# Sharing the three corner blocks of each adjacency product with the next product

**Profile.** One profiled execution on the slowest core, in us unless ns is written; L12 is line 12 of the kernel. 1 busy time (PEld: TensorE's weight loads), 2 busy tenths in 40 slices (PEclk: granted clock), 3 DMA queues, 4 the chain that ended last, 5 costly groups with the idle time before them and its releaser, 6 DMA issues.

```text
span 1779.8 us, 19127 instructions
## 1 busy us (share of the span) xinstructions
PE 1754.0 (99%) x7664; PEld 1385.8 (78%) x7664; DVE 1181.2 (66%) x1186; ACT 892.3 (50%) x1112; POOL 0.2 (0%) x4
## 2 busy tenths in 40 slices
PE   6999999999999999999999999999999999999998
PEld 2567788888877888788878888788878888888886
DVE  4998989875574445454465446354497558889986
ACT  0223445745454345554464446454464446667775
POOL 0000000000000000000000000000000000000000
PEclk9999999999999999999999999999999999999999
DMA  9766456545575556465565557365566558998994
GB/s 361 315 228 239 171 221 252 219 153 203 190 282 189 190 183 260 171 226 197 191 237 213 199 204 282 133 244 191 206 244 236 213 193 321 369 365 341 392 388 158
DMA packets 66952, 425.79 MB, mean 239 GB/s; under 512 B 7984, under 2 KB 13872, under 8 KB 15920
## 3 DMA queue, kind: packets, MB, share of 16 engines
q1 hardware_dynamic: 59616, 421.55, 63.1%
q10 hardware_dynamic: 7248, 3.02, 0.6%
HBM read 422.45 MB, written 2.10 MB: 239 GB/s over the span
## 4 chain that ended last, share of the span: by engine, by line
PE 96%; DVE 2%; ACTq 1%; issue 0%; ACT 0%; DVEq 0%
PE ps_main L945 18%; PE ps_main L943 18%; PE ps_main L944 18%; PE ps_part L943 9%; PE ps_part L945 9%; PE ps_part L944 9%; PE ps_main L949 6%; PE ps_rows L954 4%; PE ps_h L991 2%; PE ps_h L996 2%; ACTq L710 1%; DVE acc L752 1%; PE ps_h L943 0%; PE ps_h L968 0%; PE ps_h L945 0%; PE ps_h L944 0%
## 5 line engine op out<-in xcount | busy, mean ns | idle before, releaser
L933 DVE TENSOR_TENSOR pool<-land,pool 128x2048 fp32r<-128x2048 f32 x362 | 823.8, 2288 | 409.7 <-ACT pool L642 368.1
L642 ACT CAST pool<-land 128x2048 fp32r<-128x2048 f32 x298 | 568.5, 1911 | 418.9 <-PE ps_part L945 268.2
L943 PE MATMUL ps_main<-pool,x_hi 128*128 128x512 f32 x1416 | 572.9, 405 | 0.0
L945 PE MATMUL ps_main<-pool,x_lo 128*128 128x512 f32 x1416 | 551.8, 390 | 0.0
L944 PE MATMUL ps_main<-pool,x_hi 128*128 128x512 f32 x1416 | 551.4, 389 | 0.0
L944 PEld LDWEIGHTS ps_main<-pool,x_hi 128*128 128x128 f32 x1416 | 266.0, 188 | 62.9 <-issue 10.6
L943 PEld LDWEIGHTS ps_main<-pool,x_hi 128*128 128x128 f32 x1416 | 266.0, 188 | 62.9 <-issue 10.3
L945 PEld LDWEIGHTS ps_main<-pool,x_lo 128*128 128x128 f32 x1416 | 265.8, 188 | 55.9
L943 PE MATMUL ps_part<-pool,x_hi 128*128 128x512 f32 x712 | 294.1, 413 | 0.7 <-DVE x_lo L884 0.7
L945 PE MATMUL ps_part<-pool,x_lo 128*128 128x512 f32 x712 | 277.7, 390 | 0.0
L944 PE MATMUL ps_part<-pool,x_hi 128*128 128x512 f32 x712 | 277.4, 390 | 0.0
(11 more groups left out here) (97 smaller groups left out, 740.9 us busy)
## 6 DMA issues: line engine op xcount, KB each, us to landing
land<-in_at SPq DMA_DIRECT2D x334, 1024.0 KB, 4.9
land<-in_a SPq DMA_DIRECT2D x64, 1024.0 KB, 6.6
x_res<-in_x SPq DMA_DIRECT2D x8, 256.0 KB, 13.7
out<-h ACTq DMA_DIRECT2D x8, 256.0 KB, 6.5
agg<-in_xt SPq DMA_DIRECT2D x4, 256.0 KB, 10.5
h<-in_xt SPq DMA_DIRECT2D x4, 256.0 KB, 6.9
w_uv_W<-in_uv_W ACTq DMA_DIRECT2D x3, 64.0 KB, 13.9
w_vu_W<-in_vu_W ACTq DMA_DIRECT2D x3, 64.0 KB, 16.8
```

The source lines that it names most:

```text
L642: nc.scalar.copy(pool[:, HI[v], :], loaded(v)).then_inc(act_groups, 1)
L933: nc.vector.tensor_tensor(pool[:, RAW[v], :], loaded(v), pool[:, HI[v], :].bitcast(F32), ALU.subtract).then_inc(lo_done, 1)
L943: nc.tensor.matmul(bank[:, :], tile(hi, jt), block_hi, start=t.first and j == 0, stop=False)
L945: return nc.tensor.matmul(bank[:, :], tile(lo, jt), block_hi, start=False, stop=t.final and j == GJ - 1)
```

**Timings so far.**

- time, median of 3 runs: 1782.43 us (1781.34 to 1782.44)
- profiled execution: time, span: 1781.62 us, 1779.8 us
- busy: TensorE, VectorE, ScalarE: 1754.0, 1181.2, 892.3 us
- mean TensorE clock granted: 0.996
- read from HBM: 422.45 MB

**Task.**

```python
x = ln(x + relu(inv_deg * ((a*adj + (1-a)*I) @ x) @ W.T + b))          # product 0
x = ln(x + x @ W_self + (adj @ x / max(rowsum, 1)) @ W_neigh)          # product 1
u, v = x, v0
for _ in range(3):                                                     # products 2 to 7, of which
    v = mlp(adj @ u, uv_W, uv_b)                                       # the last u is never used, so
    u = mlp(adj @ v, vu_W, vu_b)                                       # five products are needed: 2 to 6
x = ln(x + v)
x = ln(x + (adj / rowsum) @ x @ W_in + (adj.T / colsum) @ x @ W_out)   # products 7 and 8
```

**Patch.**

`corner` returns no cells for any product. The three corner blocks are now marked shared: their second turn goes into a part bank of the next product, and the next product does not load them (`left` in `cells_of` is empty). Rows r1 and r2 of products 2 to 7 so get a partial sum of one block and of two blocks, each with a spill. In `turn_ready`, a row whose partial sum has one block left (so also a row with one block in all) opens a part bank only when no other is open.

```diff
@@ corner(p)
     if not 1 <= p <= NPROD - 3:
         return []
     r0, r1, r2 = rows_of(p)[:3]
-    return [(r1, r0), (r2, r0), (r2, r1)]
+    return []
@@ Plan.turn_ready
         if part:
             if (q, w.row) in self.part_open:
                 return left > 1 or self.part_open[0] == (q, w.row)
-            return len(self.part_open) < 2
+            return len(self.part_open) < (2 if left > 1 else 1)
```

**After the run.** About level: a run takes 0.31% more time than it did.

| | before | after |
|---|---|---|
| time, median of 7 runs | 1781.97 us (1781.34 to 1783.93) | 1787.61 us (1786.82 to 1789.29) |
| ratio, 95% interval | | 1.0031 (1.0021 to 1.0042) |
| profiled execution's span | 1779.8 us | 1785.4 us |
| read from HBM | 422.45 MB | 403.57 MB |

A forecast was written before the change was run, and what follows sets the result against it. The prediction took TensorE to bound the kernel, busy for 1754.0 of 1779.8 us. It added 0 us for removed work and 2 x 2.72 = 5.4 us for products 1 and 6 to 1782.4 us: 1788 us, range 1780 to 1806 us.

The forecast's parts named there:

- Nothing gained from the work removed: Whole kernel: 18 loads, 18 casts and 18 subtractions out, 12 spills in, none of it on TensorE; 0 us gained.
- TensorE runs dry in product 6: Corner of product 6, which has a layer norm: TensorE out of work for about one turn, 2.72 us.
- TensorE runs dry in product 1: Corner of product 1, which has a layer norm: TensorE out of work for about one turn, 2.72 us.
- The MLP products lose nothing: Products 2 to 5, with short epilogues: five to six turns left, 14 to 16 us, should cover them; 0 us lost.

**Why the prediction was right in its sum, and wrong in two of its terms.**

**The main cause.** The kernel got 5.6 us slower (1781.97 to 1787.61 us) because the three corner blocks of a product keep six of the 13 buffers until the next product can use them. Casts and subtractions of later blocks then start late, and TensorE, which bounds the kernel, waits. Holding the buffers alone, with the blocks loaded again as before and no second turn (the 12 matmuls of a block for the next product), made the kernel 7.8 us slower, with the same new waits at the same places and one more. Below, the lag is the time by which TensorE falls behind the kernel before, corrected for work that changed its place.

**Nothing gained from the work removed: right.** The prediction gave 0 us for the 18 loads, casts and subtractions taken out. VectorE and ScalarE got 39 and 29 us of busy time back and HBM 19 MB of reads, and the end did not come earlier, since TensorE's 7664 matmuls stayed and the other engines had idle time already.

**TensorE runs dry in product 6: right, and the term was too small.** Forecast was a dry spell of one turn, 2.7 us, because too few turns are left to cover the epilogue of the first row; the lag there grows by 3.65 us. The wait itself is 2.62 us, nearly the forecast. Of turns, the prediction counted five to six between the end of the first row and the first use of its output; in the changed kernel there are four, and six before. But the wait ends with a late subtraction of the next block, not with that output. What was left out is the clock: behind the wait TensorE was granted half its clock, and seven steps between matmuls took 2.99 us instead of 1.59 us, 1.4 us more. On the other side a wait of 0.81 us at the same corner before is gone: 2.62 + 1.40 - 0.81 = 3.21 us. The trace has most of the other 0.44 us: 0.20 us in two steps at the edges of the slow stretch (0.29 and 0.37 us instead of 0.23), and 0.22 us in a late start at 1328.55 us, behind the low part of x, which was done at 1328.40 us. With product 6 alone sharing its corner the kernel was 3.6 us slower than before. The Trainium skill, in "TensorE: Matmul & The Clock Gate", section "HAM oscillation — how this bites in real kernels", tells of matmuls that start at the lower clock after TensorE had to wait for data. This trace agrees, at a granted clock of 0.51, but with a shorter wait than the 3 to 5 us of that section's example: here 2.62 us did it.

**TensorE runs dry in product 1: wrong.** The prediction put one turn, 2.7 us, on each of the two products that end in a layer norm at this place. Product 1 gained 0.4 us instead. Four turns, instead of five before, stand between the end of its first row and the first use of that row's output, and they cover it nearly as well: TensorE's wait for x is 0.76 us there, and the kernel before has one of 0.68 us a little later. What is gone is a wait of 0.20 us for VectorE (L837) in the kernel before, where a matmul had 0.60 us to the next start instead of 0.23:

```profile
346.31 0.40 PE L945 MATMUL ps_part<-pool,x_lo 128*128 128x512 f32 x1
346.91 1.13 PE L954 MATMUL ps_h<-w_W_self,h 128*128 128x128 f32 x8 [0.20 <-DVE pre L837]
```

The gain is as large in the kernel that only holds the buffers, and this wait is missing there too, so it is the new order of work and not the second turns that gave it. No run tried this step by itself.

**The MLP products lose nothing: wrong for three of four.** The prediction counted five to six turns that were left to cover their epilogue and found that enough. The count holds (six, eight before). Products 3, 4 and 5 lost 0.75 us each, 2.3 us in all, and product 2 nothing; why it does not is open. The failing step is that the count looked at TensorE's supply of turns alone. A late cast (1.90 us) and its subtraction (2.29 us) also stand in the queues of ScalarE and VectorE ahead of the epilogue's own small steps, and TensorE waits 0.46 us for one of those, which with the slow start behind it makes the 0.75 us. With the corner of product 6 loaded again, and so only the others shared, the kernel was 1.9 us slower than before. The Trainium skill, in "PSUM — Partial Sum Buffer", section "Engine vs sequencer instructions", states that the queues of ScalarE and VectorE are strict FIFO. The trace agrees: the high part of x is done at 931.09 us, but VectorE starts its low part at 932.84 us, as the subtraction that it began at 930.63 us ends (2.29 us).

**The sum came out by compensation.** Forecast was 2.7 us for product 1, 0 for the MLP products and 2.7 us for product 6, together 5.4 us. Measured were -0.4, 2.3 and 3.65 us, together 5.5 us between the last matmuls of the two traces. The direction held, and so did the mechanism in the main, held buffers that leave TensorE without work; that 1788 us met 1787.6 us within a microsecond is luck.

**What to carry to other kernels.**

A block that is kept for a second use saves a load and costs buffers for as long as it waits; here, where the bounding engine did not wait for loads, 18 saved loads were worth nothing, and the held buffers cost 5.6 us. Before sharing, look at what stands behind the buffer: here the first thing to come late was not a load but a cast that needed a free buffer for its output, and in the queues, which here ran in order, it made the epilogue late too. To tell a held resource from the work that is done with it, hold the resource and leave the work out.

**What the runs showed of the hardware.**

One wait of 2.62 us at a place where TensorE had been busy before (3.00 of 3.00 us from 1315 to 1318 us, at a granted clock of 1.00) was enough for the granted clock to fall to half for about 3 us (0.51 in the window from 1324 to 1327 us), and it did so in all three kernels with that wait: the changed one, the one in which product 6 alone shares its corner, and the one that only holds the buffers. The waits of 0.81 us (before) and 1.81 us (buffers only held) had no lower clock behind them. In the changed kernel this cost at least 1.4 us on top of the 2.62 us that the wait lasted.
